# Graph attention and a product-key expert layer: two split column pairs, a later start of the adjacency rows, expert loops over two groups

**Profile.** One profiled execution on the slowest core, in us unless ns is written; L12 is line 12 of the kernel. 1 busy time (PEld: TensorE's weight loads), 2 busy tenths in 40 slices (PEclk: granted clock), 3 DMA queues, 4 the chain that ended last, 5 costly groups with the idle time before them and its releaser, 6 DMA issues.

```text
span 1727.3 us, 51570 instructions
## 1 busy us (share of the span) xinstructions
PE 1272.0 (74%) x19547; PEld 1058.9 (61%) x19547; DVE 1449.0 (84%) x6142; ACT 899.1 (52%) x1363; POOL 403.2 (23%) x776
## 2 busy tenths in 40 slices
PE   0864699999999994137976686686876966966645
PEld 0553599999999994114454474475564654744534
DVE  3565589898999996884899999999999999999953
ACT  0656798888888882323353442442633533524201
POOL 0011000000000003401452352442533533523330
PEclk9975699999999997556577787777866877877767
DMA  6689411121212114111000000000000000000000
GB/s 166 116 189 241 138 56 71 47 80 44 84 44 84 43 44 116 38 43 33 1 2 12 2 13 1 13 13 1 13 13 1 13 13 1 13 7 6 13 12 8
DMA packets 36305, 79.77 MB, mean 46 GB/s; under 512 B 7514, under 2 KB 26509, under 8 KB 35980
## 3 DMA queue, kind: packets, MB, share of 16 engines
q1 hardware_dynamic: 27544, 53.27, 8.9%
q0 software_dynamic: 3744, 22.14, 6.8%
q10 hardware_dynamic: 4820, 1.85, 0.4%
HBM read 85.22 MB, written 13.95 MB: 57 GB/s over the span
## 4 chain that ended last, share of the span: by engine, by line
DVE 25%; PE 12%; POOL 7%; issue 5%; ACT 4%; DVEq 0%; POOLq 0%; DMA 0%; ACTq 0%
DVE f_oa L1472 5%; PE f_psb L1245 4%; DVE f_idx L1416 3%; PE f_pss L1154 3%; DVE f_zr L1405 2%; DVE f_idx L1411 2%; POOL f_ecand L1566 2%; POOL f_cand L1566 2%; PE f_psb L1235 2%; DVE f_top L1409 2%; DVE f_top L1401 2%; DVE f_wob L1469 2%; DVE f_ob L1470 2%; ACT f_qT L1294 1%; DVE f_ob L1468 1%
## 5 line engine op out<-in xcount | busy, mean ns | idle before, releaser
L518 ACT ACTIVATE g_amask<-yT,g_nv 128x1664 fp8e4<-128x1664 f32 x256 | 410.5, 1671 | 56.5 <-PE g_acc L596 49.5
L1235 PE MATMUL f_psb<-f_wob,f_oa 92*128 92x32 f16 x1664 | 92.5, 188 | 190.3 <-DVE f_oa L1472 179.3
L596 PE MATMUL g_acc<-g_xo,g_amask 128*128 128x132 f16 (+1 forms) x3584 | 216.1, 216 | 3.6 <-DVE g_amask L567 2.8
L1235 PEld LDWEIGHTS f_psb<-f_wob,f_oa 92*128 92x128 f16 x1664 | 90.0, 104 | 194.1 <-DVE f_oa L1472 181.9
L596 PEld LDWEIGHTS g_acc<-g_xo,g_amask 128*128 128x128 fp8e4 x3584 | 203.6, 96 | 4.0 <-DVE g_amask L567 3.0
L596 PE MATMUL g_acc<-g_xo,adjT 128*128 128x66 f16 x4992 | 183.2, 193 | 7.6 <-DMA g_nv<-negv 7.6
L551 DVE TENSOR_SCALAR g_dmask<-yT,g_nv 128x1664 fp8e4<-128x1664 f32 x160 | 166.2, 1081 | 12.6 <-PE g_acc L596 12.6
L596 PEld LDWEIGHTS g_acc<-g_xo,adjT 128*128 128x128 fp8e4 x4992 | 164.7, 97 | 7.8 <-DMA g_nv<-negv 7.8
L567 DVE SCALAR_TENSOR_TENSOR g_amask<-g_amask,adjT 128x832 uint32<-128x832 uint32 x128 | 130.4, 1019 | 14.1 <-ACT g_amask L518 13.9
L596 PE MATMUL g_acc<-g_xo,g_dmask 128*128 128x132 f16 (+1 forms) x2208 | 134.7, 211 | 0.0
L596 PEld LDWEIGHTS g_acc<-g_xo,g_dmask 128*128 128x128 fp8e4 x2208 | 126.9, 96 | 0.0
(11 more groups left out here) (256 smaller groups left out, 3049.0 us busy)
## 6 DMA issues: line engine op xcount, KB each, us to landing
yT<-in_adj POOLq DMA_DIRECT2D x25, 831.8 KB, 10.6
g_xo<-scratch_x SPq DMA_DIRECT2D x16, 858.0 KB, 5.9
yT<-scratch_u SPq DMA_DIRECT2D x16, 832.0 KB, 4.3
scratch_x<-wqT SPq DMA_DIRECT2D x8, 429.0 KB, 12.1
scratch_x<-downT SPq DMA_DIRECT2D x8, 429.0 KB, 13.6
f_x<-scratch_x SPq DMA_DIRECT2D x26, 128.0 KB, 2.2
out<-f_x SPq DMA_DIRECT2D x25, 128.0 KB, 1.7
p_xs<-in_x SPq DMA_DIRECT2D x3, 768.0 KB, 7.8
```

The source lines that it names most:

```text
L518: ins = s_.activation(buf[n][:, c, :], ub[s], ACT.Sign, bias=nv[s][:, UNIT * j + c:UNIT * j + c + 1], scale=-1.0, saturate=False)
L596: return t_.matmul(acc[s][:, b, at:at + cols], weights, moving, start=first, stop=False, skip_group_check=True)
L1235: last = t_.matmul(bank[:].rearrange("p (b m g) -> p b m g", b=EB, g=QUAD)[:, :, m, :], oa[:, at // QUAD].rearrange("p a g -> p (a g)"), w ...
```

**Starting point.**

| what | before |
|---|---|
| median of 3 runs | 1722.21 us (1717.76 to 1728.55) |
| profiled execution, its own time | 1729.07 us |
| its span | 1727.3 us |
| VectorE busy | 1449.0 us, 84% |
| TensorE busy | 1272.0 us, 74% |
| ScalarE busy | 899.1 us, 52% |
| GpSimd busy | 403.2 us, 23% |
| DMA, mean of the span | 46 GB/s |
| TensorE busy, 300 to 400 us | 100.00 us |
| VectorE busy, 300 to 400 us | 92.06 us |
| VectorE busy, 1000 to 1100 us | 96.02 us |
| moved from 31 to 52 us | 13, 2, 0 and 0 GB/s in slices of 5.25 us |
| exclusive-ors (L584), one a pass | first at 211.0 us, 16th at 649.9 us: 29.3 us a pass |

**Reference program.**

```python
h = (layernorm(x) @ W_w.T + W_b).reshape(N, 8, 32)
e = leaky_relu(s_src[:, None, :] + s_dst[None, :, :], 0.2)
e = where(adj[:, :, None] == 0, -1e9, e)
x = x + elu(einsum('ijh,jhd->ihd', softmax(e, axis=1), h))
# experts: 8 heads, 128 + 128 keys, 16 of each half, 16 of the 256 sums
q = (layernorm(x) @ Wq.T + bq), normalised by head
sc0, ix0 = top_k(s0, 16); sc1, ix1 = top_k(s1, 16)
fs, pos = top_k(all sums of sc0 and sc1, 16); fi = (ix0 + ix1)[pos]
out = sum(gelu(x @ down[fi]) * softmax(fs) * up[fi])
x = x + out
```

**Modification.** Three parts. In attention two of VectorE's five pairs are split (the second and the fourth, instead of the third). In the first stage the transfers of adjacency rows wait for all four parts of x instead of three; the rows that go along stand at tiles 0, 3, ..., 24, a tenth goes behind the loop; the heads' factors have three buffer pairs instead of two; and the matmuls of the column sums are spread over the remaining rows. In the experts every engine's loop but the transfers' runs over two groups, and VectorE's reciprocal (`invert`), which stood between the two selections of a turn with a wait for GpSimd's expert sums, stands behind both.

```diff
--- before.py
+++ after.py
@@ -32,12 +32,13 @@
 EPS = 1e-5
 UNIT = 2
 BY_DVE = 5
-SPLIT = (2,)
+SPLIT = (1, 3)
 AMASKS, DMASKS = 4, 2
 CREDIT = 16
 COMBINE = (1, 2, 3)
 FILLS = 4
-ALONG = (1, 4, 7, 10, 13, 16, 19, 22, 25)
+ALONG = (0, 3, 6, 9, 12, 15, 18, 21, 24)
+DONE = len(ALONG) + 1
 
 
 def chain(eng, sem, per=0, turn=0):
@@ -121,11 +122,13 @@
         flat = xs[:].rearrange("p t d -> p (t d)")
         prod = [[flat[:, (2 * s + n) * T * HA:(2 * s + n + 1) * T * HA].rearrange("p (t d) -> p t d", d=HA) for n in range(2)]
                 for s in range(2)]
-        xb = [room[:, 0:T * 2 * HA].rearrange("p (t a) -> p t a", t=T) for room in keep.spare]
+        rooms = keep.spare + [flat[:, m * T * HA:(m + 1) * T * HA].bitcast(FP16) for m in (4, 5)]
+        xb = [room[:, 0:T * 2 * HA].rearrange("p (t a) -> p t a", t=T) for room in rooms]
+        XB = len(xb) // 2
 
         def part(h, n):
 
-            return xb[2 * n + h % 2]
+            return xb[XB * n + h % XB]
         stage = keep.stage
         NS = len(stage)
         pack = sb("p_pack", [P, P // 2], BF16)
@@ -147,7 +150,7 @@
         dm_done, m_bc = sem("p_dm"), sem("p_mbc")
         ut_mm, ut_done, mxp_done, mxt_done = sem("p_utmm"), sem("p_utdone"), sem("p_mxp"), sem("p_mxt")
         uc_done = sem("p_ucol_done")
-        arg_done, exp_done, scaled, u_st, x_st = sem("p_arg"), sem("p_exp"), sem("p_scaled"), sem("p_ust"), [sem("p_xst0"), sem("p_xst1")]
+        arg_done, exp_done, scaled, u_st, x_st = sem("p_arg"), sem("p_exp"), sem("p_scaled"), sem("p_ust"), [sem(f"p_xst{n}") for n in range(XB)]
         pad_done, hs_done, nv_done = sem("p_pad"), sem("p_hs"), sem("p_nv")
         prod_b, prod_d, xb_high, xb_low = sem("p_prodb"), sem("p_prodd"), sem("p_xbh"), sem("p_xbl")
 
@@ -170,10 +173,10 @@
                 for h in range(H):
                     for n in range(2):
                         sp.wait_ge(xb_low, 2 * h + n + 1)
-                        sp.dma_start(scratch_x[h, :, n], part(h, n)).then_inc(x_st[h % 2], 16)
+                        sp.dma_start(scratch_x[h, :, n], part(h, n)).then_inc(x_st[h % XB], 16)
                 sp.wait_ge(u_st, 32)
-                for s in range(2):
-                    sp.wait_ge(x_st[s], 32 * (H // 2))
+                for s in range(XB):
+                    sp.wait_ge(x_st[s], 32 * len(range(s, H, XB)))
 
             @block.vector
             def _(dve):
@@ -252,6 +255,7 @@
                 link(v.tensor_reduce(mxp[:], uv[:, 0:T - 1, H:2 * H].rearrange("p t h -> p h t"), AX.X, ALU.max))
                 v.tensor_tensor(mxp[0:LAST, :], mxp[0:LAST, :], uv[0:LAST, T - 1, H:2 * H], ALU.max).then_inc(mxp_done, 1)
                 v.tensor_copy(ucol[:].rearrange("p a h t -> p a t h"), uv[:, :, 0:H].rearrange("p (a t) h -> p a t h", a=2)).then_inc(uc_done, 1)
+                edges(len(ALONG))
                 dve.wait_ge(mxt_done, 1)
                 link(v.reduce_max(mx[:], ps_b[0:H, 0:P], AX.X))
                 v.tensor_scalar(dmx[:], ident[0:H, 0:H], mx[:, 0:1], None, ALU.mult).then_inc(dm_done, 1)
@@ -284,9 +288,9 @@
                         dve.wait_ge(xb_high, 2 * h + n + 1)
                         o = part(h, n)
                         v.tensor_tensor(o[:, :, HA:2 * HA], prod[h % 2][n], o[:, :, 0:HA], ALU.subtract).then_inc(xb_low, 1)
-                        if len(ALONG) + 2 * h + n < T:
-                            edges(len(ALONG) + 2 * h + n)
-                for t in range(len(ALONG) + 2 * H, T):
+                        if DONE + 2 * h + n < T:
+                            edges(DONE + 2 * h + n)
+                for t in range(DONE + 2 * H, T):
                     edges(t)
                 v.tensor_scalar(keep.negv[:], uv[:, :, H:2 * H].rearrange("p t h -> p h t"), -1.0, None, ALU.mult).then_inc(nv_done, 1)
                 dve.wait_ge(hs_done, 1)
@@ -300,8 +304,8 @@
                     g.memset(stage[s][:, N:NP], 0.0).then_inc(pad_done, 1)
 
                 pool.wait_ge(pad_done, NS)
-                for n in range(PARTS - 1):
-                    pool.wait_ge(in_x[n], 16)
+                for n in range(PARTS):
+                    pool.wait_ge(in_x[n], 32 if n == PARTS - 1 else 16)
                 for t in range(T):
                     rows = LAST if t == T - 1 else P
                     if t >= NS:
@@ -356,6 +360,7 @@
                 for half in range(2):
                     act.wait_ge(ut_mm, half + 1)
                     s_.activation(uT[half][:], ps_u[half][0:HT * H, 0:P], ACT.Copy).then_inc(ut_done, 1)
+                place(len(ALONG))
                 act.wait_ge(arg_done, 1)
                 s_.activation(dexp[:], bexp[:], ACT.Exp, scale=0.2).then_inc(exp_done, 1)
                 act.wait_ge(exp_done, 1)
@@ -364,15 +369,15 @@
                 s_.activation(t1, t1, ACT.Exp)
                 s_.activation(keep.c[:].rearrange("p h t -> p t h"), tv[:], ACT.Exp)
                 for h in range(H):
-                    if h >= 2:
-
-                        act.wait_ge(x_st[h % 2], 32 * (h // 2))
+                    if h >= XB:
+
+                        act.wait_ge(x_st[h % XB], 32 * (h // XB))
                     for n, ready in enumerate((prod_b, prod_d)):
                         act.wait_ge(ready, h + 1)
                         s_.activation(part(h, n)[:, :, 0:HA], prod[h % 2][n], ACT.Copy).then_inc(xb_high, 1)
-                        if 2 * h + n and len(ALONG) + 2 * h + n - 1 < T:
-                            place(len(ALONG) + 2 * h + n - 1)
-                for t in range(len(ALONG) + 2 * H - 1, T):
+                        if 2 * h + n and DONE + 2 * h + n - 1 < T:
+                            place(DONE + 2 * h + n - 1)
+                for t in range(DONE + 2 * H - 1, T):
                     place(t)
 
             @block.tensor
@@ -424,6 +429,16 @@
                             last = t_.matmul(ps_a[n % 2][:, (j - cuts[m]) * (P // 2):(j - cuts[m] + 1) * (P // 2)],
                                              stage[t % NS][:, j * P:(j + 1) * P], pack[:], start=True, stop=True)
                         last.then_inc(filled, 1)
+                rest = T - DONE
+                share = [T * n // rest for n in range(rest + 1)]
+
+                def hsums(n):
+                    for t in range(share[n], share[n + 1]):
+                        rows = LAST if t == T - 1 else P
+                        last = t_.matmul(ps_s[:, 0:H * HA], ones[0:rows, :], haug[0:rows, t].rearrange("p h d -> p (h d)"),
+                                         start=t == 0, stop=t == T - 1)
+                    if n == rest - 1:
+                        last.then_inc(hs_done, 1)
                 pe.wait_ge(pk_done, 2)
                 transposes(0, 0)
                 for t in range(T):
@@ -440,16 +455,11 @@
                 pe.wait_ge(dm_done, 1)
                 t_.matmul(ps_s[:, 0:H], ones[0:H, :], dmx[:], start=True, stop=True).then_inc(m_bc, 1)
 
+                fill(len(ALONG))
                 pe.wait_ge(arg_done, 1)
-                for t in range(len(ALONG), len(ALONG) + 4):
+                for t in range(DONE, T):
                     fill(t)
-                for t in range(T):
-                    rows = LAST if t == T - 1 else P
-                    last = t_.matmul(ps_s[:, 0:H * HA], ones[0:rows, :], haug[0:rows, t].rearrange("p h d -> p (h d)"),
-                                     start=t == 0, stop=t == T - 1)
-                last.then_inc(hs_done, 1)
-                for t in range(len(ALONG) + 4, T):
-                    fill(t)
+                    hsums(t - DONE)
 
 
 def attention(nc, scratch_u, scratch_x, keep):
@@ -1274,8 +1284,10 @@
                     scores(g)
 
                 pe.wait_ge(in_up, 16 * QUAD)
-                with pe.Fori(0, NGRP - 2) as g:
-                    turn(g)
+                turn(0)
+                with pe.Fori(0, (NGRP - 3) // 2) as i:
+                    for s in range(2):
+                        turn(2 * i + 1 + s)
                 turn(NGRP - 2, False)
                 turn(NGRP - 1, False)
 
@@ -1364,7 +1376,8 @@
                     deviations(g)
                     scores(g)
                 weights(0)
-                with act.Fori(0, NGRP - 2) as g:
+
+                def turn(g):
                     queries(g + 2)
                     transposed(g)
                     statistics(g + 2)
@@ -1374,6 +1387,10 @@
                     scores(g + 2)
                     weights(g + 1)
                     results(g)
+                turn(0)
+                with act.Fori(0, (NGRP - 3) // 2) as i:
+                    for s in range(2):
+                        turn(2 * i + 1 + s)
                 for g in (NGRP - 2, NGRP - 1):
                     transposed(g)
                     merged(g)
@@ -1421,14 +1438,9 @@
                     dve.wait_ge(S_["facd"], g + 1)
                     v.reciprocal(fac[:], facn[:]).then_inc(S_["inverted"], 1)
 
-                def select(g, t, more=True):
+                def select(g, t):
 
```

(21 more changed lines are left out.)

**Forecast.** Each stage was given its own limit: transfers in the later first stage, TensorE in attention, VectorE in the experts. Savings of 14, 8 and 15 us summed to 37 us, giving 1685 us, range 1672 to 1704 us.

**Effect.** New time over old: 0.9733, so faster.

The changed kernel takes 1677.68 us (median of 4 runs, 1676.05 to 1679.35) against 1724.2 us before (median of 4, 1717.76 to 1728.55): 46.5 us less. The ratio is 0.9733, with a 95% interval of 0.9698 to 0.9768. The profiled execution has a span of 1677.4 us, where before it was 1727.3 us. That execution of before lay some 5 us above its median, so stage lengths from the two traces add up to more (49.9 us) than the medians do.

What follows compares the result with a forecast made beforehand.

Steps and rivals of the forecast that it cites:

- forecast 14 us: First stage: x lands near 17 us, tile loop starts some 18 us earlier, later rows fill the idle gap; 14 us.
- The 12 us by TensorE's streamed columns: Attention: a second split pair removes 1,716 of 65,208 streamed columns, 0.77 us a pass, 12 us in all.
- so I count 8 us of the 12: Attention: with an added exclusive-or of 1.025 us, VectorE is needed about 28.0 of 28.5 us a pass; 8 us counted.
- forecast 15 us: Experts, bound by VectorE: 12 us from the wait before the reciprocal and 3 us from half of the loop's turns.
- 12 of the 13.5 us before the reciprocal: Experts: reciprocal behind the second selection no longer waits for GpSimd's sums; 12 us, less a short wait for candidates.
- half of 7.0 us at the loop's turn: Experts: half of the loop's turns go, so VectorE's 7.0 us of waits there shrink by 3 us.
- The strongest way to a slower kernel: VectorE limits attention, 16 passes grow 2 us each, longer loops cost the reciprocal's saving, first stage unchanged: about 1750 us.

**Why the prediction was right, and where its terms were not.**

**What made the kernel faster.** Three stages gave time. Each part was undone alone from the 1677.68 us of the changed kernel: without the experts' two edits it took 25.1 us more (1702.78 us), with the adjacency rows started after three quarters of x again 16.4 us more (1694.13 us), without the second split pair 12.3 us more (1690.0 us). The forecast was 1685 us with 1672 to 1704 us as the range, from 14, 8 and 15 us for first stage, attention and experts. All three parts gave time by the waits and columns that the forecast named, but all three terms were too small, and in the experts the waits were not the separate prices that it took them for.

**First stage, forecast 14 us, measured 16.4 us (17.1 us in the traces).** The forecast was that the last quarter of x lands near 17 us instead of 36.2 us if the rows wait for it, and that the rows, though later, fill an idle gap. It landed at 20.3 us, so the loop over the tiles began 16 us earlier; the first row's transfer was issued at 20.9 instead of 12.5 us. In spite of these 8 us the rows lost nothing, because before the change the DMA engines stood almost still from 31 to 52 us: four buffers were full, the loop that empties them had not begun, and GpSimd waited 37.8 us at a stretch to start the next row (11.2 us at most after the change). The 14 us took off too much for the later rows: with the rows started early again, x landed at 36.4 us and all of the gain was gone. The share in transfers agrees with the Trainium skill, "DMA: Bandwidth & Descriptors", section on queues, rings and completion order, by which a DMA engine serves in turn the queue rows that have work: x and the rows come over two queues, and the last quarter of x lost 16 us when the rows joined it. The third buffer pair and the other tile order were said only to help to keep the transfers busy. With the rows started early again attention began at 195.6 us, against 195.8 us before, so without the later start they gave 0.2 us; what they give with it was not tried.

**Attention, forecast 8 us, measured 12.4 us in the traces (12.7 us with the second split pair taken back; the whole kernel then took 12.3 us longer).** The 12 us by TensorE's streamed columns (1,716 of 65,208 a pass, 0.77 us of 29.3) were right. The step that failed is "so I count 8 us of the 12", a discount for a VectorE that would be needed 28.0 of 28.5 us. VectorE waited for TensorE 42.6 us in 16 passes before and 14.8 us after. The 28 us between are about the 16.4 us of new exclusive-ors and the 12.4 us by which the passes shrank. So all of the new work and of the shorter time fitted into old waits, and TensorE waited for a mask once in all, for 2.8 us, as before the change. The discount was not foolish: with one more exclusive-or a pass on VectorE the kernel took 1688.71 us, attention 9.7 us more than with the change alone, and TensorE waited once in nearly every pass. The second pair is about the last that fits.

**Experts, forecast 15 us, measured 25.1 us.** The forecast added two waits of VectorE as if each were a price: 12 of the 13.5 us before the reciprocal, and half of 7.0 us at the loop's turn. Moving the reciprocal back alone cost 10.5 us and the loops over one group alone 4.8 us, which looks like that sum; both together cost 25.1 us (23 us by the ratios; the stage is 23.4 us shorter between the traces of before and after). The step that failed is that these are two terms. They are links of one ring. A turn is bound either by VectorE's own work, 65.3 us, or by a chain from VectorE's one-hots over the jump, TensorE's scatter and final matmuls (9.2 us for 32 of them), the queries and statistics by TensorE and ScalarE, and GpSimd's sums, back to VectorE's reciprocal. With both edits undone, the one turn without a jump took 65.3 us and the nine with one 68.1 to 68.5 us: such a turn was 3 us longer, where VectorE's issue gap shows 0.6 to 1.0. Behind the jump VectorE finished the products that TensorE waits for 1.2 to 1.6 us later; the rest was added by TensorE, whose final matmuls took 9.2 to 9.3 us instead of 8.5 and what follows them up to the scores' sums 19.8 to 20.4 us instead of 18.8, at a lower granted clock. With loops of two groups and the reciprocal between the selections, turns without a jump took 65.3 to 65.5 us but for the last (67.0 us), and those with one 67.1 to 68.5 us. With the reciprocal behind both selections and loops over one group the jump turns took 65.9 to 66.5 us. In the changed kernel the turns without a jump take 64.9 to 65.3 us, and those with one 65.9 to 66.9 us. So the reciprocal's move takes GpSimd's last expert sums, 1.8 us, and VectorE's wait for them out of the ring, and the loops of two groups spare five of the nine jumps.

**Why the parts undone add up to more.** 25.1 + 16.4 + 12.3 are 53.8 us, the whole change gave 46.5. Turns of the short and the long kind mix: of nine jump turns in the profiled execution before the change two took 66.1 and 66.4 us and seven 67.8 to 68.0 us, where with only the experts undone all nine were long. TensorE's granted clock goes with it. From the end of the scatter to the end of the 32 final matmuls TensorE took 7.9 us at a mean granted clock of 0.90 in the two short turns, 8.8 to 9.4 us at 0.75 to 0.80 in the seven long ones, and 9.2 to 9.3 us near 0.76 in all nine with the experts undone. The chain stays with VectorE in the two short turns and crosses TensorE for 19.9 us in the long ones. That it isn't the jump alone shows in one turn without a jump: with the reciprocal alone moved back, the last turn took 67.0 us, with 9.5 us at 0.74 for these matmuls, where the five others without a jump took 65.3 to 65.5 us, with 7.9 to 8.4 us at 0.85 to 0.90. So a part of what a jump seems to cost is the lower clock of TensorE in that turn; what decides between the two kinds was not tried. A gap of TensorE can lengthen the ring as well: with the split pair alone undone it had gaps of up to 2.0 us behind each jump, its jump turns took 67.4 to 68.1 us, and the untouched experts 901.0 instead of 893.9 us. With intervals of some 0.35% on each ratio, much of the 7 us can also be noise.

**The strongest way to a slower kernel** was VectorE as the limit in attention together with costly long loop bodies, 1750 us. Neither came. VectorE stayed just under TensorE, and the longer bodies gained: instruction transfers rose from 1.79 to 2.65 MB on one queue, and VectorE's issue gap at a jump stayed between 0.6 and 0.9 us.

**Not forecast:** between attention and experts, in code that was not touched, the changed kernel lost 3.0 us (143.9 against 140.9 us), and the runs of the experiments 0.9 to 3.3 us. The cause was not looked for.

**What to carry to other kernels.**

When a loop spreads over several engines, follow the chain once around from an instruction to its next occurrence. If it leaves the busiest engine and comes back by a wait, however short, every link of it can cost time, so price an edit by the change of the turn's length and not by the idle time in front of one instruction, and look at TensorE's granted clock in a short and in a long turn before the difference is put down to the edit. A load that everything waits for should not share the transfers with loads that only fill buffers; here an idle gap of the DMA engines shortly after was the sign that it did. Idle time on a second engine can be taken up almost to the end, here 28 of 43 us without a loss, while the next 16 us of work cost 10.

**What the runs showed of the hardware.**

A loop's jump shows on VectorE as 0.6 to 1.0 us of issue time at the first instruction of the body. In four of the eight traces, the changed kernel's among them, 0.3 to 0.6 us more follow at every jump, at the first instruction that waits for an earlier one of its own engine; in one trace they follow at two of four jumps, and in the other three, that of before among them, no such wait is over 0.3 us. In turns without a jump both are absent. The gap at a jump agrees with the Trainium skill, "Runtime: NRT & Kernel Launch", section on instruction fetch mechanics, which says that a taken branch whose target isn't in the current window forces a transfer of the target page before execution goes on. Doubling the body left each issue gap about as long as it was (2.8 us in 4 turns, 7.0 us in 9) and cut their number from 9 to 4.

Where the loop's code lies may matter as well. Two kernels differ from the changed one only ahead of the experts: one has a split pair less, so more matmuls on TensorE and fewer exclusive-ors on VectorE, the other an exclusive-or a pass more on VectorE. In the profiled execution of each a further gap stood one or a few instructions behind every jump, on TensorE in the first (1.5 to 2.0 us), on VectorE in the second (1.8 to 1.9 us), and the experts took 901 instead of 893.9 us. A second transfer of code, needed soon behind the jump's target, would look like this; the records show the gap and not its cause. An edit in one stage went here with a shift of 7 us in another, 0.4% of the kernel, and it is the stage lengths of the traces that tell it apart.
